# A tile's short products ahead of the sums in TensorE's step of a graph-attention kernel

### What does this kernel compute?

```python
def gat_conv(x, src, dst, W, a_src, a_dst, b):
    h = (x @ W).reshape(-1, H, C)                       # 4 heads of 64
    alpha_s = jnp.einsum('nhc,hc->nh', h, a_src)
    alpha_d = jnp.einsum('nhc,hc->nh', h, a_dst)
    e = jax.nn.leaky_relu(alpha_s[src] + alpha_d[dst], 0.2)
    m = jax.ops.segment_max(e, dst, num_segments=N)
    ex = jnp.exp(e - m[dst])
    s = jax.ops.segment_sum(ex, dst, num_segments=N)
    alpha = ex / (s[dst] + 1e-16)
    out = jax.ops.segment_sum(h[src] * alpha[:, :, None], dst, num_segments=N)
    return out.reshape(-1, H * C) + b

xn = layernorm(x)                                       # edges and one loop per node
x = x + gat_conv(relu(gat_conv(xn, layer 1)), layer 2) + mix(xn)
x = x + ffn(layernorm(x))                               # top 2 of 16 experts, then a layer norm
# mix: q, k, v of 8 heads; k and v normalised; q @ (k.T @ v) / n @ Wout.T + bout
```

### What was edited?

In TensorE's list of both edge stages the steps of a tile change places with the sums. In the first stage `fin_turn` and `project` stand directly behind `targets` and ahead of `add`; `dots` stays behind `add`. In the second stage the order `add`, `gates`, `fin_turn`, spare products, `mix` becomes `mix`, `gates`, `fin_turn`, `add`, spare products. The offsets, the waits inside the steps and the other engines are as before.

```diff
-                chunks(pe, nothing, nothing, (1, targets), (2, add), (7, fin_turn, True), (7, dots, True), (8, project, True), (1, while_gathered("g_half", 1)),
+                chunks(pe, nothing, nothing, (1, targets), (7, fin_turn, True), (8, project, True), (2, add), (7, dots, True), (1, while_gathered("g_half", 1)),
                        (1, after_logits), (5, keys, True), (4, values, True), (1, after_placed(2)))
...
-                chunks(pe, nothing, nothing, (1, targets), (2, add), (12, gates, True), (10, fin_turn, True), (1, while_gathered("g_half", 2)), (7, mix, True),
+                chunks(pe, nothing, nothing, (1, targets), (7, mix, True), (12, gates, True), (10, fin_turn, True), (2, add), (1, while_gathered("g_half", 2)),
                        (1, while_gathered("g_in", 2)), (1, after_logits), (1, after_placed(3)))
```

### What did one profiled run look like?

One profiled execution on the slowest core, in us unless ns is written; L12 is line 12 of the kernel. 1 busy time (PEld: TensorE's weight loads), 2 busy tenths in 40 slices (PEclk: granted clock), 3 DMA queues, 4 the chain that ended last, 5 costly groups with the idle time before them and its releaser, 6 DMA issues. The chain is left out here.

```text
span 2945.6 us, 56016 instructions
## 1 busy us (share of the span) xinstructions
PE 2306.1 (78%) x12223; PEld 1818.2 (62%) x12224; DVE 1827.1 (62%) x4382; ACT 925.0 (31%) x2254; POOL 1959.0 (67%) x1934
## 2 busy tenths in 40 slices
PE   1737887878788787728888888888888749999996
PEld 0525555555555555526666666766676539999984
DVE  5655666666666666556666666666666574555545
ACT  0512333333333333301222222222222224444445
POOL 0357777777777777557777777777777406666654
PEclk9969999999999999969999999999999879999998
DMA  3734555555555555345555555555555355565555
GB/s 69 228 102 134 140 139 138 137 138 142 141 139 141 137 137 141 88 152 154 156 150 155 149 153 149 160 148 154 150 155 150 95 149 98 103 107 102 102 90 182
DMA packets 274989, 401.59 MB, mean 136 GB/s; under 512 B 91136, under 2 KB 187799, under 8 KB 274905
## 3 DMA queue, kind: packets, MB, share of 16 engines
q0 software_dynamic: 102496, 253.89, 34.7%
q1 hardware_dynamic: 128745, 101.18, 13.2%
q10 hardware_dynamic: 43680, 45.76, 4.8%
HBM read 346.42 MB, written 54.62 MB: 136 GB/s over the span
## 5 line engine op out<-in xcount | busy, mean ns | idle before, releaser
L949 POOL DMA_INDIRECT gathered<-table,idx x1568 | 1591.8, 1015 | 506.6 <-issue 438.2
L1275 PE MATMUL psA_e<-scaled,hotf 128*128 128x260 f32 x3136 | 748.1, 392 | 67.6 <-issue 62.9
L1275 PEld LDWEIGHTS psA_e<-scaled,hotf 128*128 128x128 f32 x3136 | 588.9, 193 | 159.2 <-issue 74.1
L1249 PE MATMUL psA_e<-mixM,ident 128*128 128x256 f32 x1372 | 348.0, 391 | 91.4 <-DVE hotf L1019 85.2
L1249 PEld LDWEIGHTS psA_e<-mixM,ident 128*128 128x128 f32 x1372 | 254.0, 193 | 153.9 <-issue 122.9
L1144 ACT ACTIVATE scaled<-t_e 128x32 f32<-128x32 f32 x196 | 45.0, 230 | 807.6 <-DVE t_e L1015 801.6
L1688 POOL DMA_INDIRECT moe_d<-xscaled,xtarget x113 | 179.4, 1587 | 122.9 <-DVE xtarget L1632 52.0
L1019 DVE TENSOR_TENSOR hotf<-iota,code_r 128x1024 f32<-128x1024 bf16 x196 | 240.7, 1228 | 0.0
L1026 DVE TENSOR_TENSOR scaled<-gathered,psDW_e 128x2048 f32<-128x2048 f32 x98 | 223.8, 2283 | 25.5 <-ACT psDW_e L1145 25.5
L1026 DVE TENSOR_TENSOR scaled<-gathered,psW_e 128x2048 f32<-128x2048 f32 x98 | 223.7, 2283 | 22.0 <-ACT psW_e L1145 21.5
L1013 DVE TENSOR_TENSOR z_e<-both_e,gathered 128x32 f32<-128x32 f32 x196 | 38.2, 195 | 312.7 <-DMA gathered<-table,idx 302.6
(11 more groups left out here) (319 smaller groups left out, 3186.4 us busy)
## 6 DMA issues: line engine op xcount, KB each, us to landing
w<-codes_d SPq DMA_DIRECT2D x196, 256.0 KB, 3.7
gathered<-table,idx POOLq DMA_INDIRECT x1584, 3.3
w<-in_L_ffn_w ACTq DMA_DIRECT2D x8, 2048.0 KB, 19.6
xb<-in_L_ffn_b SPq DMA_DIRECT2D x113, 128.0 KB
table<-acc POOLq DMA_DIRECT2D x49, 130.0 KB
table<-acc ACTq DMA_DIRECT2D x49, 130.0 KB, 2.3
xnT_d<-xnT ACTq DMA_DIRECT2D x49, 128.0 KB, 1.8
w<-xnT_d SPq DMA_DIRECT2D x49, 128.0 KB, 3.7
```

The costliest lines, as they stand in the source:

```text
L949: pool.indirect_dma_start(out=G[:, q, k, :], out_offset=None, in_=table, in_offset=bass.IndirectOffsetOnAxis(ap=idx[:, q, k:k + 1], axis=0 ...
L1249: pe.matmul(psA[:, q, 0:C], ident[:], idle_rhs, start=True, stop=True)
L1275: ins = pe.matmul(psA[:, q, 0:GW], hotf[:, q, k, :], scaled[:, par, k, :], start=(k == 0), stop=(k == KT - 1))
```

### How long did it take before?

| | |
|---|---|
| time, median of 3 | 2938.16 us |
| the profiled execution | 2947.23 us, span 2945.6 us |
| busy: PE, VectorE, ScalarE, GpSimd | 2306.1, 1827.1, 925.0, 1959.0 us |
| granted TensorE clock, 350 to 1200 us and 1500 to 2270 us | 0.99 and 0.98 of full speed |
| waits of TensorE, 400 to 1200 us: `targets` for the scaling | 58.0 us, 69 times |
| the same: `values` and `keys` for the logits | 53.4 and 51.4 us |

### What happened to the run time?

About level: a run takes 0.27% less time than it did.

The kernel with the new order takes 2932.18 us (median of 17 runs, 2923.45 to 2946.3) against 2939.93 us (17 runs, 2933.65 to 2947.58). The ratio is 0.9973, 95% interval 0.9961 to 0.9985: 0.27% faster, about 8 us. The profiled execution has a span of 2935.8 us, 9.8 us under the one before, and the same 56016 instructions.

A forecast was written before the change was run, and what follows sets the result against it. The prediction took GpSimd's gathers to bound the kernel where the change acts. Its terms summed to zero on the path, leaving only how GpSimd's and VectorE's work fall together: 2937 us forecast, range 2924 to 2953 us.

The forecast's parts named there:

- GpSimd's gathers bound the edge stages: Where the change acts, GpSimd's gather indirections were said to bound the kernel: 2098.4 us busy and idle, 71% of 2938.16 us.
- the delay of the sums is off the path inside the loop: First edge stage: sums end 1.8 us later, mostly work moved; VectorE meanwhile stands 0.64 us waiting for a gather.
- The new waiting of the first stage's projection for the relu: First edge stage, TensorE: the projection moved ahead of the sums waits for the relu, about 0.7 us new waiting per tile.
- The rival: Later sums delay the next chunk's scaling and GpSimd's gather: 56 us over 49 tiles, 2994 us; slower by over 0.2%: 0.24.
- None of it reaches the chain of gathers, so the sum is zero on the path: Both edge stages: the reordering of short products and sums was claimed not to delay or advance GpSimd's gathers, zero us.
- The term put at zero: Effect of the new order on the path, second stage's mixing included as moving the same way; claimed zero.
- The bound of 21.6 us: Inside the stages: the most faster consumers could give back, from GpSimd's 129 waits for scaling and index loads, about 21.6 us.
- what remains is how GpSimd's and VectorE's work fall against each other: With zero on the path, only the chance alignment of GpSimd's and VectorE's work was left to move the time; no separate size.
- A time within 0.2% of the one before: Whole kernel: practically no change, given a chance of 0.54, against 0.22 for faster and 0.24 for slower.

### Why was the prediction partly right?

**What was measured, and its cause.** The kernel became 0.27% faster, by about 8 us, with an interval of 4.4 to 11.5 us. The main cause is the end of the second edge stage. There the mixing of the third tile from the end used to stand behind the last chunk's sums (3.75 us), which must wait for that chunk's scaling; now it stands ahead of them. It starts 4.6 us earlier in the two runs that set the order of that end by itself (3.5 us in the profiled pair), the chain from tile to tile starts earlier with it, and the stage ends about 5 us earlier: from the start of the last scaling to the first instruction of VectorE behind the stage's steps four traces with the old order there show 27.9 us, four with the new one 23.0 us on average. With the new order in that one step alone those 23.0 us came back and the kernel took 2934.8 us against 2938.08 us, a ratio of 0.9990 whose interval just reaches 1.0000; with the new order everywhere but the old one in that end it took 2936.9 us, a ratio of 0.9998, and the gain was gone. The first stage has no part in it that the runs could tell: with the new order there alone the ratio was 1.0001 (0.9986 to 1.0015), with the new order in the second stage alone 0.9977.

**That GpSimd's gathers bound the edge stages: right, and sharper than it was put.** In eight traces the time from a stage's first to its last gather was 970 to 973 us plus the held time, in both stages and both orders. Held time is what gathers take over their usual 0.95 us; 84.6 of the 103.7 us of it in the trace before belong to gathers that start while VectorE's one-hot compare runs and end 0.82 us behind it. With that compare cut into four instructions the old order's gathers were busy 70.4 us less and the kernel took 2885.5 us in place of 2938.69 us.

**That the delay of the sums is off the path inside the loop: right.** The new waiting of the first stage's projection for the relu was put at 0.7 us per tile; it was 0.45 us, 48 times, and VectorE still waited 0.62 us for a gather behind it in the tile looked at. The rival, that the later sums hold up the scaling and so the gathers and cost 56 us, did not come: the time to the last gather, held time taken off, was 970 to 973 us in either order.

**"None of it reaches the chain of gathers, so the sum is zero on the path": this step failed.** The conclusion went from the loop to the whole stage, and from rows of the first stage to the second, whose mixing was taken to move the same way without a row of its own. Behind the last chunk's gathers there is no chain of gathers left to hide the order; the path there is scaling, sums, mixing, statistics and division, tile after tile, and it is the order of TensorE's list that decides whether a mixing that is ready waits for the sums. The term put at zero measured 4.9 us (27.9 against 23.0 us), and the trace before had it: the third mixing from the end began at 2321.83 us, while the rows it needs from ScalarE (L1154 and L1207) had ended at 2316.41 and 2316.87 us.

```profile
2315.35 1.06 ACT L1154 ACTIVATE w<-acc,rden 128x64 f32 x4 [0.45 <-issue]
...
2316.32 0.55 ACT L1207 ACTIVATE w<-psY,w 128x256 f32<-128x256 f32 x1
...
2321.83 1.03 PE L1335 MATMUL psY<-mixM,w1e 128*128 128x256 f32 x4
```

The bound of 21.6 us on what faster consumers of the gathered rows could give back was read from GpSimd's waits alone. Those can't contain the end of the stage, nor held time, which stands in the gathers' busy time: cutting the compare gave back 53 us of the kernel's time.

**That what remains is how GpSimd's and VectorE's work fall against each other: it is there, as chance as far as the runs show.** Held time in the first stage differed by 9 us between traces with the same order, enough to hide the effect: in the profiled pair of before and after it gave 7.3 of the 9.8 us, and it suggested a wrong first theory, that held time was the whole gain. With the compare cut in both orders, held time was 17.4 and 17.3 us in the second stage, and the new order was still 4.1 us faster.

**The number.** 2937 us were forecast and 2932.18 us measured, inside the range of 2924 to 2953 us. That is no merit of the sum: the range is 29 us wide, and the term that was left out is 5 us. A time within 0.2% of the one before was held likeliest, and the measured ratio of 0.9973 lies beyond that, though its interval reaches from 0.9961 to 0.9985. The end of the stage explains about 5 of the 8 us; the other 3 us are within the interval and stay open. A candidate is less held time in the second stage, where the three traces with the new order in the loop have 40.0 to 45.3 us and the three with the old one 44.5 to 47.3 us; they overlap.

### What carries over to other kernels?

In a software pipeline that one engine bounds, a new order of another engine's steps can be free in the loop, as here, and still count in the steps behind the bounding engine's last work: read the end of each stage by itself, from that work to the first instruction of what follows. In such an end, put what is ready ahead of what waits for the last data. And when two traces differ, split the difference by place before naming a cause: the largest part of it can be chance.

### What did the hardware show?

VectorE's one-hot compare holds GpSimd's gathers up. In the trace before, 148 gathers longer than 0.99 us start during a compare, and all of them end 0.81 to 0.83 us behind the end of one: one of them took 1.44 us behind a compare that ended at 1908.97 us; the next, which starts during the 2.28 us scaling, takes 0.95 us. The 132 gathers that had started ahead of a compare took 0.97 us at most. The compare reads two tensors in SBUF, the scaling one in SBUF and one in PSUM. The compares held the gathers for 84.6 us in both stages of the trace before; with the compare cut into four instructions it was 22.4 us, and the kernel took 2885.5 us in place of 2938.69 us, although VectorE's compares rose from 240.7 to 281.6 us. The Trainium skill, page "SBUF — State Buffer", section "SBUF: two separate sides", says that a VectorE instruction with two SBUF inputs and a GpSimd instruction that reads SBUF exclude each other, and that the second to start waits for the whole of the first; this trace agrees for gathers that start second, by the 0.82 us. That a compare would wait for a gather is not shown: every compare took 1.21 to 1.30 us. The Trainium skill, on the same page, section "Who interferes with whom", names this kind of instruction, `tensor_tensor`, as one that did not stall GpSimd's DMAs in a probe; here it did, 1.44 us against 0.95 us, and the measurement decides.

TensorE's granted clock fell inside the end of the stage in both orders. In the old order it was 0.50, the 1.2 GHz level, during the second of the last three mixings (2328.3 to 2333.2 us, behind an idle time of 3.23 us). In the new order that mixing ran at 1.00, the 2.4 GHz level (2316.7 to 2319.8 us, behind 0.89 us), and the clock was 0.55 on average during the third (2323.3 to 2328.2 us, behind 3.21 us).
